# Attention heads: order of values, head product and mix, inverse sums spread by GpSimd, and an order of its own for the last steps

## The diff under test

Six things change. The pieces of the values product are taken in two steps instead of four and always behind the scores. The head product goes from step 8i+12 to 8i+13 and the mix from done+6 to done+7. The inverse sums are first spread along the free axis by GpSimd into a new tile `rinv_of` and then turned by four transposes, where eight matmuls with a broadcast operand stood. From step 60 on, the heads pass has a written-out order in which head 6 uses `wide[0]`, the transposes of block 62 use `wide[1]`, the sums of the last head come in two halves, and VectorE reads three of the last four half tiles of turned probabilities. VectorE adds the mix of head 6, straight from PSUM. Some filler products (`keep_busy`) at the end are gone and `last_mix(1)` stands directly behind `turn_h2(0)`. The out pass keeps its order.

```diff
--- before.py
+++ after.py
@@ -407,7 +407,7 @@
                 slots.append((done - 21 if i >= 2 else -1, "keys", i))
-            slots += [(done + (1 if i < heads - 1 else -1), "sums", i)] + [(done + 6, "mix", i)] * (i < heads - 1)
+            slots += [(done + 1, "sums", i)] * (i < heads - 1) + [(done + 7, "mix", i)] * (i < heads - 2)
         else:
@@ -425,8 +425,8 @@
     slots = head_slots(heads)
-    head_steps = {} if out else {8 * i + 12: i for i in range(NI - 1)}
-    last_step = max([slots[-1][0], *head_steps]) + 1
+    head_steps = {} if out else {8 * i + 13: i for i in range(NI - 2)}
+    last_step = slots[-1][0] + 1 if out else ST - 4
     keys = lambda i: a.xt_halves if out else a.keys[i % 2]
@@ -436,6 +436,7 @@
     columns_of = lambda p: slice(p * 2 * P, (p + 1) * 2 * P)
+    turned_bank = lambda q: k.wide[1] if q == ST - 2 and not out else k.pair
     part_of = lambda t, p: t.rearrange("p (t c) -> p t c", t=2)[:, :, columns_of(p)]
@@ -444,7 +445,10 @@
         sem(n) for n in ("input_turned", "halves_act", "halves_dve", "input_doubled", "xt_act", "xt_dve"))
-    last_mixed, mask_step = sem("last_mixed"), sem("mask_step")
+    last_mixed, mask_step, rinv_spread, late_read, last_sums, last_inv, rows_read = (sem(n) for n in ("last_mixed", "mask_step", "rinv_spread", "late_read", "last_sums", "last_inv", "rows_read"))
+    h2_summed, mix_issued = sem("h2_summed"), sem("mix_issued")
+    sums_at = [k.wide[0][:, H2 + p * 2 * P:H2 + (p + 1) * 2 * P] for p in range(2)]
+    last_head_in, rows_in = [k.wide[1], k.pair], [k.wide[0][:, H2:H2 + 2 * P], k.pair[:, 0:2 * P]]
     slot_of = {(kind, i): m for m, (_, kind, i) in enumerate(slots)}
@@ -477,11 +481,13 @@
                     pe.wait_ge(leaky_ready, head_steps[q - 1] + 1)
-                if q >= 1:
-                    pe.wait_ge(turned_read, 2 * q)
+                if turned_bank(q) is k.wide[1]:
+                    pe.wait_ge(scaled, ST)
+                elif q >= 1:
+                    pe.wait_ge(turned_read, 2 * (q - (q == ST - 1 and not out)))
                 for mc in range(NC):
                     for t in range(2):
-                        last = nc.tensor.transpose(half_of(k.pair, t)[:, mc * F:(mc + 1) * F], a.probs[q % RING][tile_of(t), mc * P:(mc + 1) * P], k.ident[tile_of(t), tile_of(t)])
+                        last = nc.tensor.transpose(half_of(turned_bank(q), t)[:, mc * F:(mc + 1) * F], a.probs[q % RING][tile_of(t), mc * P:(mc + 1) * P], k.ident[tile_of(t), tile_of(t)])
                         if mc == NC - 1:
@@ -502,7 +508,11 @@
-                pe.wait_ge(turned_read, 8 * LAST + 4 * j + 4)
+                if out or j == 0:
+                    pe.wait_ge(turned_read, 8 * LAST + 4 * j + 4)
+                else:
+                    pe.wait_ge(late_read, 3)
+                    pe.wait_ge(turned_read, 8 * LAST + 5)
                 for block in blocks:
@@ -534,10 +544,9 @@
                 elif kind == "sums":
-                    pe.wait_ge(rinv_ready, i + 1)
+                    pe.wait_ge(rinv_spread, i + 1)
                     for j in range(G):
-                        for t in range(2):
-                            last = nc.tensor.matmul(k.bank_m[tile_of(t), j * P:(j + 1) * P], a.rinv[:, 2 * j + t:2 * j + t + 1].broadcast_to([P, F]), k.ident[:, :], start=True, stop=True)
+                        last = nc.tensor.transpose(k.bank_m[:, j * P:(j + 1) * P], a.rinv_of[:, 2 * j:2 * j + 2, :].rearrange("p t f -> p (t f)"), k.ident[:, :])
                 elif kind == "mix":
@@ -576,7 +585,7 @@
                 live = 0 <= n < LAST
-                pieces = ((0, 1), (2, 3), (), ())[c] if out and live else (c,) if live else ()
+                pieces = () if not live else ((0, 1), (2, 3), (), ())[c] if out else ((0, 1), (), (2, 3), ())[c]
                 behind_head = step - 1 in head_steps
@@ -585,16 +594,12 @@
                         slot(m)
-                if live and c == 3:
-                    for piece in pieces:
-                        weigh_values(n, piece)
                 if not behind_head and step + 4 < ST:
...
                     head(head_steps[step], step)
-                if live and c < 3:
-                    for piece in pieces:
-                        weigh_values(n, piece)
+                for piece in pieces:
+                    weigh_values(n, piece)
                 for m in at_step(step):
@@ -609,47 +614,84 @@
+            def head_in_front(i):
+                pe.wait_ge(ctx_ready, i + 1)
+                pe.wait_ge(scaled, ST - 1)
+                for t in range(2):
+                    last = nc.tensor.matmul(half_of(k.wide[0], t), a.wh[tile_of(t), i, :], a.ctx[tile_of(t), :], start=True, stop=True)
+                last.then_inc(head_done, 1)
+            def part_of_sums(p):
+                pe.wait_ge(rinv_spread, NI + p)
+                if p == 0:
+                    pe.wait_ge(leaky_ready, NI - 1)
+                else:
+                    pe.wait_ge(last_inv, 1)
+                for j in range(2):
+                    at = 2 * (2 * p + j)
+                    last = nc.tensor.transpose(sums_at[p][:, j * P:(j + 1) * P], a.rinv_of[:, at:at + 2, :].rearrange("p t f -> p (t f)"), k.ident[:, :])
+                last.then_inc(last_sums, 1)
+            def mix_in_front(i):
+                pe.wait_ge(leaky_ready, i + 1)
+                pe.wait_ge(slot_read, len(slots))
+                for t in range(2):
+                    last = nc.tensor.matmul(k.bank_m[tile_of(t), :], a.wo[:, i, :], half_of(a.leaky, t), start=True, stop=True)
+                last.then_inc(mix_issued, 1)
...
                 pe.wait_ge(ctx_ready, NI + p)
-                pe.wait_ge(turned_read, 2 * ST)
-                if p == 1:
-                    pe.wait_ge(leaky_ready, NI)
+                pe.wait_ge(late_read, 2 + p)
                 for t in range(2):
-                    last = nc.tensor.matmul(half_of(k.pair, t)[:, columns_of(p)], a.wh[tile_of(t), NI - 1, :], a.ctx[tile_of(t), columns_of(p)], start=True, stop=True)
+                    last = nc.tensor.matmul(half_of(last_head_in[p], t)[:, columns_of(p)], a.wh[tile_of(t), NI - 1, :], a.ctx[tile_of(t), columns_of(p)], start=True, stop=True)
                 last.then_inc(head_done, 1)
...
                 pe.wait_ge(leaky_ready, NI + p)
-                pe.wait_ge(slot_read, len(slots))
-                if p == 1:
-                    pe.wait_ge(mixed, 2 * NI - 1)
+                pe.wait_ge(mixed, 2 * (NI - 2) + 1)
                 for t in range(2):
...
-                pe.wait_ge(mixed, 2 * NI - 1 + p)
+                pe.wait_ge(h2_summed, p + 1)
+                pe.wait_ge(leaky_ready, NI + p)
+                if p == 0:
+                    pe.wait_ge(last_inv, 2)
                 for t in range(2):
...
                     at = (2 * p + j) * P
-                    last = nc.tensor.transpose([k.wide[0][:, H2:N], k.pair][p][:, j * P:(j + 1) * P], a.xt_halves[:, at:at + P], k.ident[:, :])
+                    last = nc.tensor.transpose(rows_in[p][:, j * P:(j + 1) * P], a.xt_halves[:, at:at + P], k.ident[:, :])
                 last.then_inc(h2_turned, 1)
-            pe.wait_ge(scaled, ST)
+            before_last = LAST - 1
+            turn_probs(ST - 4)
+            head_in_front(NI - 2)
+            turn_probs(ST - 3)
+            weigh_values(before_last, 0)
+            weigh_values(before_last, 1)
+            turn_probs(ST - 2)
+            weigh_values(before_last, 2)
+            weigh_values(before_last, 3)
+            turn_probs(ST - 1)
+            part_of_sums(0)
+            mix_in_front(NI - 2)
             weigh_last_values(0)
+            part_of_sums(1)
             last_head(0)
...
             last_mix(0)
-            keep_busy(nc, k, 1, k.bank_u)
             last_head(1)
             turn_h2(0)
+            last_mix(1)
             keep_busy(nc, k, 1, k.bank_u)
-            last_mix(1)
-            keep_busy(nc, k, 3, k.bank_u)
             turn_h2(1)
@@ -706,26 +748,45 @@
                 exponentials(q)
-            for step in range(last_step + 1):
+            for step in range(last_step + (1 if out else 2)):
                 if step - 1 in head_steps:
...
                     read_turned(step)
+                if step == ST - 4 and not out:
+                    act.wait_ge(head_done, NI - 1)
+                    nc.scalar.activation(a.leaky[:, :], k.wide[0][:, :], ACT.Prelu, bias=a.bh[:, NI - 2:NI - 1], alpha=LEAK).then_inc(leaky_ready, 1)
                 if step + 2 < ST:
...
+            def read_sums(p):
+                act.wait_ge(last_sums, p + 1)
+                nc.scalar.activation(a.inv[:, columns_of(p)], sums_at[p], ACT.Copy).then_inc(last_inv, 1)
+            def read_last_head(p):
+                act.wait_ge(head_done, NI + p)
+                if p == 0:
+                    act.wait_ge(mix_issued, 1)
```

(69 more changed lines are left out.)

## The computation

```python
def gat_layer(x, graph, W, b):
    h = x @ W
    s = jnp.einsum('bnd,bmd->bnm', h, h) * graph
    s = jnp.where(s == 0.0, NEG_INF, s)
    a = jax.nn.softmax(s, axis=2)
    return jnp.einsum('bnm,bmd->bnd', a, h) + b
heads = jax.vmap(lambda W, b: gat_layer(flow_x, graph, W, b))(Wh, bh)
cat = jnp.moveaxis(heads, 0, 2).reshape(B, N, H * D)
x = jax.nn.leaky_relu(cat, negative_slope=0.01)
out = gat_layer(x, graph, W_out, b_out)
return jax.nn.leaky_relu(out, negative_slope=0.01)
```

## Where the time went without the edit

| | us |
|---|---|
| median of 3 runs (lowest to highest) | 497.92 (475.81 to 511.79) |
| the profiled execution | 478.24 |
| its span on the slowest core (all cores: 471.3 to 476.2) | 476.2 |
| TensorE busy in the span | 407.9 (86%) |
| VectorE busy | 372.3 (78%) |
| ScalarE busy | 278.0 (58%) |
| GpSimd busy | 90.3 (19%) |

### Profiler output for the unedited kernel

One profiled execution on the slowest core, in us unless ns is written; L12 is line 12 of the kernel. 1 busy time (PEld: TensorE's weight loads), 2 busy tenths in 40 slices (PEclk: granted clock), 3 DMA queues, 4 the chain that ended last, 5 costly groups with the idle time before them and its releaser, 6 DMA issues. The chain is left out here.

```text
span 476.2 us, 8042 instructions; the slowest of 8 cores (471.3 to 476.2 us)
## 1 busy us (share of the span) xinstructions
PE 407.9 (86%) x3194; PEld 201.1 (42%) x3194; DVE 372.3 (78%) x522; ACT 278.0 (58%) x432; POOL 90.3 (19%) x61
## 2 busy tenths in 40 slices
PE   4999979878999999999999897977868998877771
PEld 1444454623444545454545453733644332223221
DVE  0005887489998999989898989159667889999975
ACT  1000020337788887888777787526734578899932
POOL 0000000100000000010101010100012368999930
PEclk9999899998999999999999999997996699999995
DMA  8994800040000000000000000000004000000001
GB/s 227 255 146 114 307 9 1 6 172 1 1 1 2 1 1 1 2 2 1 1 1 1 0 4 0 3 0 0 3 1 178 0 1 0 1 0 2 0 0 22
DMA packets 13620, 17.52 MB, mean 37 GB/s; under 512 B 8960, under 2 KB 10240, under 8 KB 13456
## 3 DMA queue, kind: packets, MB, share of 16 engines
q1 hardware_dynamic: 13584, 17.02, 12.8%
HBM read 16.75 MB, written 0.26 MB: 36 GB/s over the span
## 5 line engine op out<-in xcount | busy, mean ns | idle before, releaser
L662 ACT ACTIVATE l_probs<-l_probs,l_neg_max 128x1024 f32<-128x1024 f32 x72 | 82.9, 1152 | 40.9 <-DVE l_neg_max L749 40.9
L737 DVE TENSOR_TENSOR l_scaled_scores<-wide,adj_rows 128x1024 f32<-128x1024 f32 x72 | 87.5, 1216 | 11.1 <-PE wide L472 11.1
L749 DVE CUSTOM_DVE_ANT_0 l_probs<-l_scaled_scores,l_probs 128x1024 f32<-128x1024 f32 x72 | 87.3, 1213 | 0.1
L672 ACT ACTIVATE l_probs_t<-pair 128x512 f32<-128x512 f32 x144 | 77.4, 589 | 10.7 <-PE pair L484 10.1
L472 PE MATMUL wide<-l_keys,l_xt 64*128 64x512 f32 x256 | 71.3, 633 | 0.3 <-DVE l_scaled_scores L737 0.3
L484 PEld LDWEIGHTS pair<-ident,l_probs 64*128 64x128 f32 x1152 | 44.5, 141 | 56.1 <-issue 46.7
L498 PE MATMUL spare<-l_probs_t,xn 128*64 128x256 f32 x480 | 65.0, 392 | 0.0
L484 PE MATMUL pair<-ident,l_probs 64*128 64x64 f32 x1152 | 51.9, 231 | 15.3 <-ACT l_probs_t L672 11.0
L744 DVE TENSOR_SCALAR l_probs<-l_scaled_scores 128x1024 f32<-128x1024 f32 x72 | 49.0, 681 | 0.1
L498 PEld LDWEIGHTS spare<-l_probs_t,xn 128*64 128x64 f32 x480 | 29.1, 136 | 38.3 <-issue 23.5
L1236 DVE SCALAR_TENSOR_TENSOR adj_rows<-wide,l_agg_f,l_beta 128x1024 f32<-128x1024 f32 x32 | 40.8, 1276 | 1.2 <-PE wide L1006 1.0
(11 more groups left out here) (290 smaller groups left out, 555.3 us busy)
## 6 DMA issues: line engine op xcount, KB each, us to landing
adjT<-in_adjT SPq DMA_DIRECT2D x8, 512.0 KB, 9.9
adj_rows<-in_adj SPq DMA_DIRECT2D x8, 512.0 KB, 10.2
adjT_early<-in_adjT SPq DMA_DIRECT2D x1, 2048.0 KB, 8.6
l_adjT_late<-in_adjT SPq DMA_DIRECT2D x1, 2048.0 KB, 10.0
l_w_raw<-in_weight SPq DMA_DIRECT2D x2, 768.0 KB, 18.8
l_whT<-in_WhT SPq DMA_DIRECT2D x2, 256.0 KB, 20.9
l_wh<-in_Wh SPq DMA_DIRECT2D x2, 256.0 KB, 5.4
xn<-in_x SPq DMA_DIRECT2D x1, 256.0 KB, 3.1
```

The lines of the kernel that those rows point to most:

```text
L662: nc.scalar.activation(a.probs[q % RING][:, :], a.probs[q % RING][:, :], ACT.Exp, bias=a.neg_max[:, col:col + 1], scale=-1.0, accum_out=a. ...
L672: nc.scalar.activation(a.probs_t[n % 2][:, :, turned_columns(c, t)], half_of(k.pair, t).rearrange("p (m n) -> p m n", n=F), ACT.Copy).then ...
L737: nc.vector.tensor_tensor(by_parity(a.scaled_scores[q % 2][:, :]), by_parity(k.wide[q % 2][:, :]), adj_by_parity(q % NC), ALU.mult).then_i ...
L749: nc.vector.tensor_tensor_reduce(out=a.probs[q % RING][:, :], in0=a.scaled_scores[q % 2][:, :], in1=a.probs[q % RING][:, :], scale=-1.0, s ...
```

## Measured

Faster: a run takes 1.5% less time than it did.

Four runs of the changed kernel have a median of 467.23 us (465.95 to 470.89). The ratio to the kernel before is 0.985, with a 95% interval from 0.9815 to 0.9884. The four runs before have a median of 486.87 us (475.73 to 511.79); the ratio compares fast runs alone, so it leaves out the 497.92 and 511.79 us and belongs beside the 475.8 us of the lowest time: 1.5% less is 7 us (5.5 to 8.8). That is faster by less than 2%.

What follows compares the result with a forecast made beforehand. TensorE and VectorE were both taken to nearly bound the heads pass. About 6 us from seven heads plus 3 us at the end made 9 us, taken off 475.8 and 478.2 us, hence 467.5 us; range 461 to 477 us.

Steps and rivals of the forecast that it cites:

- The period and the sum: Heads pass: 24.4 us a head, 0.9 less, seven times, about 6 us; with 3 us at the end, 9 us.
- The likeliest class, within 2%: Whole kernel: time within 2% of before, chance 0.52; faster by over 2% had 0.43, slower 0.05.
- The base and what reaches the total: Whole kernel: 9 us off the lowest and the profiled execution's times, 475.8 and 478.2 us, hence 467.5 us.
- TensorE's time as the measure of a head: Heads pass: TensorE's work per head falls from 24.6 to about 23.9 us, mostly through shorter sums.
- The place of the head product: Heads pass: without two pieces of values before the next transposes, some 0.5 us of idle time is kept.
- The values in pairs: Heads pass, fourth step: scores ahead of values bring the late score product about 1 us forward.
- GpSimd's copy off the path: Heads pass: GpSimd's copy of the inverse sums is off the path; no size given.
- The end: End of heads pass: last exponential freed about 1.5 us earlier, about 1.5 more from other changes, together 3 us.
- The strongest way to the other side: TensorE stands about 1.5 us per head before transposes behind the head product; end work queues behind values: 482 us.

## Looking back

### Why the prediction was right in its sum, and wrong in its base and in what makes the sum

The main cause: TensorE is busy for 97% of a head before and after, and its instructions of one head became shorter, while its waits stayed about as short as before. A head fell from 25.35 to 24.47 us. Counted from one instruction's start to the next, 0.48 us come from the values, taken in pairs, and 0.39 from the sums by four transposes; TensorE's idle time went from 0.72 to 0.77 us. Of what was tried, only the parts together kept both. With the sums alone changed, and GpSimd's additions moved out of VectorE's way, a head took 25.23 us; with the pairs alone it took 26.24; with all but the late places of head product and mix, 25.79; with all but the pairs, 25.35; with all but the shorter sums, 24.91.

The heads pass took 206.8 us in place of 215.8. By place in the timeline, about 5.6 of these 9.0 us lie in the steps and 3.4 behind the last row minimum. By experiment the split is another: with the new steps and the old end the pass took 211.2 us on the two cores whose clock stayed full, so the new steps give 4.6 us there and the new end 4.4.

- **The period and the sum.** Forecast were 24.4 us a head, 6 us from the heads, 3 from the end and 467.5 us. Measured were 24.47, 5.6, 3.4 and a median of 467.23. The likeliest class, within 2%, came true. That the period fits so well is in part luck: the sums were put at 0.3 us too much, the pairs' shorter time on TensorE at nothing, and the idle time at some 0.5 us where it is 0.77.
- **The base and what reaches the total.** This step failed. The 9 us were taken off the lowest time and the profiled one, 475.8 and 478.2 us, so the forecast time stands 6% below the median of 497.92 us that was known, and the text did not say so; the measured ratio of 0.985 is a gain of 1.5%. Nine off these two times makes 466.8 to 469.2 us, 468.0 in the middle, and the text does not say how it comes to 467.5. Beside 475.8 us the ratio makes 7 us (5.5 to 8.8), less than 9. The heads pass did give 9.0 us at the median of the cores, and the median span of the cores fell by 9.9 (472.7 to 462.8), but the time is that of the slowest core. Its span fell by only 7.3 us (476.2 to 468.9) in the two profiled executions: its heads pass was 8.9 us shorter, its part ahead of that 1.3 us longer (98.1 and 99.4 us) and what follows the out pass 0.3 us longer. The part ahead differs by 7 us among the cores of one execution after the change, so which core is the slowest is settled largely there.
- **TensorE's time as the measure of a head.** The prediction read 24.6 us of TensorE's work per head as the limit and took 0.7 us off for the sums. The limit is right in the new order, the size was too large: four transposes of 128 columns were busy for 0.66 us, not the estimated 0.35, and the instruction behind them came 0.39 us earlier (0.59 in place of 0.98). Putting the matmuls back made that 1.02 in place of 0.59 us in the new order, and cost 0.44 us a head. In the old order the transposes gave only 0.12, in one execution of each kernel: 0.10 went to the piece of values ahead of them, which took 1.01 in place of 0.91 us, and 0.17 to the next but one transposes, which came later behind ScalarE's reads of the sums and the turned tile.
- **The place of the head product.** The prediction set it down as a cost, some 0.5 us of idle time. TensorE does stand 0.4 us before the head product and 0.4 between the next scores and transposes, but it stood 0.44 and 0.28 us before too, so the cost is 0.05. Its sign in the balance is wrong: with head product and mix back in their old steps and all else as changed, a head took 1.32 us more, as two sets of transposes met and the second waited 1.3 us for ScalarE.
- **The values in pairs.** The prediction saw only that scores move ahead of values, about 1 us. It did not name that two pieces in a row took 1.88 us where two lone ones took 2.03, four times a head (0.48 us over a whole head, as two of the lone pieces took only 0.91 and 0.92), nor that the values of a head end a step earlier. With lone pieces put back, VectorE stood 1.2 us a head before the context product, and a head took 0.88 us more. VectorE's wait for scores did fall, from 1.5 to 0.45 us a head, as forecast in kind.
- **GpSimd's copy off the path.** True in the changed kernel, where the mean fill was 686 ns against 678, but the change also made GpSimd's two additions wait for two more fills. In the old order, with the copy ahead of additions left at their old fills, a head took 0.73 us more than with the additions moved. The Trainium skill, SBUF — State Buffer, section "SBUF: two separate sides", says that VectorE and GpSimd share one pair of ports as an exclusive lock. By that rule the trace agrees that they hold each other up: where they overlapped, VectorE's fill and minimum lasted 0.53 and 0.25 us longer, and GpSimd's two additions 0.94 us together. Which of them held the ports at a time, the trace does not show.
- **The end.** Forecast were 1.5 us for the last exponential and 1.5 behind it; measured were 2.0 and 1.4. The reason given for the first was that the head before the last is read early and out of another bank. The exponential did come sooner, but another bank is not needed for it: with the old end behind the new steps it also started 1.50 us behind the last row minimum, since the head product's later step already puts its read behind the exponential. There the time is lost behind it, 18.8 us to the first score product of the out pass in place of 14.4. With that end the heads pass took 4.4 us more on two cores and up to 7.1 on others, where TensorE's granted clock fell to its lower level.
- **The strongest way to the other side**, TensorE standing 1.5 us before the transposes behind the head product, did not occur: it stood 0.4 us. It did in kind where pairs and the early head product met. Its price of 482 us was more than its own words give: without both gains the base of 475.8 to 478.2 us is left.

What stays open: that ScalarE's read of the sums takes back part of what the shorter sums gain in the old order was read from the timeline, and was not tried by moving that read. The later places of head product and mix were not tried in the kernel before by themselves, nor one without the other. With the sums changed as well they took 25.35 us a head, no less than the 25.23 without them, so what is on record shows them to pay only together with the pairs. Why the old end loses 4.4 us behind the last exponential was read from one wait of 1.97 us and was not taken apart.

### What to carry to other kernels

An in-order engine that is 97% busy does not make every microsecond taken from it a gain: of the 0.39 us that shorter sums freed, 0.12 reached the head in one order and all of it in another. Look at what stands between two uses of one PSUM tile: here, with a product between them the read was hidden, and with none the engine waited 1.3 us for it, more than the shorter work had saved. Judge the parts of a reordering together: here the pairs alone lost 0.89 us a head, and with the others they gained 0.88. When GpSimd gets one more instruction, check at which of VectorE's operations the ones behind it now land.

### What was not expected of the hardware

With the new steps and the old end, the granted clock of TensorE fell within the heads pass on some cores only: after a stretch of 5 us with 2.54 us busy, core 0 had 0.50 (1.2 GHz) for the next 5 us, while core 3, after a stretch with 2.69 us busy, kept 1.00. This made cores of one execution differ by 2.5 us in the same instructions. In the changed kernel core 0 kept 1.00 (2.4 GHz) there, and all eight cores took the same 206.8 us. With lone pieces of values in the new order, four cores with a full clock took 212.2 to 212.3 us and four that had 0.66 to 0.71 in one stretch of 5 us took 213.8 to 213.9.

Sixteen f32 passes of values took 1.88 us in a row, against 2.03 in two groups of eight with other kinds of instruction between them; why was not tried.
